# A graph kernel's first stage: the first row group loaded by halves, another order of mirrors, and 2 I added by GpSimd

### What is the reference?

```python
def adjacent_mat(adj):
    adj = adj + jnp.eye(adj.shape[0], dtype=adj.dtype)
    deg = jnp.sum(adj, axis=1)
    dinv = jnp.where(deg > 0, deg ** (-0.5), 0.0)
    return dinv[:, None] * adj * dinv[None, :]

h = relu(layernorm(x))
x = x + adj @ (adjacent_mat((adj + adj.T) * 0.5) @ h)
# then the second layer: masked attention on layernorm(x) with W_q, W_k, W_v
```

### What was edited?

Three things. The pairs (0, 1), (0, 2), (0, 3) are loaded and summed by halves: first two tile rows of all three, then the other two; the first quarter of x is loaded behind block (0, 0), its statistics are taken ahead of the first sums, and the scales of row group 0 come in two units. The mirrors follow a list of places, and the first products begin at place 14 instead of 20, with a gap of two places ahead of row 4. And TensorE transposes the diagonal tiles like all others; GpSimd adds 2 I to them in place behind the sums, while the row sums get the 2 from a constant column.

```diff
-LAG_M, LAG_X = 6, 20
+LAG_X = 14
-    PARTS = NQ + 1
+    PARTS = NQ + 2
+        HALF = QT // 2
+        ORDER = [(0, i) for i in range(QT)]
+        ORDER += [(q, HALF * w + i) for w in range(2) for q in range(1, NQ) for i in range(HALF)]
+        ORDER += [(q, i) for q in range(NQ, len(PAIRS)) for i in range(QT)]
+        MIRRORS = [(1, 4), (2, 5), (3, 6)]
+        MIRRORS += [(QT + i, 13 + i) for i in range(QT)] + [(2 * QT + i, 17 + i) for i in range(3)]
+        MIRRORS += [(NQ * QT + i, 19 + i) for i in range(1, QT)] + [(2 * QT + 3, 23)]
+        MIRRORS += [(3 * QT + i, 24 + i) for i in range(QT)]
+        MIRRORS += [(k, 8 + k) for k in range(5 * QT, 7 * QT)] + [(k, 7 + k) for k in range(7 * QT + 1, 9 * QT)]
+        MIRRORS += [(k, 6 + k) for k in range(9 * QT + 1, BATCHES)]
+        UNITS = [(0, HALF), (HALF, QT)] + [(QT * g, QT * g + QT) for g in range(1, NQ)]
+        def first_at(t):
+            return LAG_X + FIRST * t + (2 if t >= QT else 0)
...
-            for q, (g, h) in enumerate(PAIRS):
+            block_in(0, 0, 0)
+            sp.dma_start(H0[:, 0:QT, :], x_t[:, 0:QT, :]).then_inc(x_in0[0], 16)
+            for w in range(2):
+                for h in range(1, NQ):
+                    half_in(PAIRS.index((0, h)), h, w)
+            for q, (g, h) in list(enumerate(PAIRS))[NQ:]:
                 block_in(q, g, h)
...
-                    if c > t:
-                        last = nc.tensor.transpose(blk, S[:, c, t * P:(t + 1) * P], ident[:, :])
-                    else:
-                        if n == 0:
-                            pe.wait_ge(ident2_ready, 1)
-                        nc.tensor.matmul(blk, S[:, t, t * P:(t + 1) * P], ident[:, :], start=True, stop=False)
-                        last = nc.tensor.matmul(blk, ident2[:, :], ident[:, :], start=False, stop=True)
+                    last = nc.tensor.transpose(blk, S[:, c, t * P:(t + 1) * P], ident[:, :])
...
             def first_hi(t):
+                if t < QT:
+                    act.wait_ge(diag_done, t + 1)
                 if t % QT == 0:
-                    act.wait_ge(s_added, rows_added(t // QT))
-                    act.wait_ge(mirrored, rows_mirrored(t // QT))
+                    act.wait_ge(s_added, QT)
+                    act.wait_ge(mirrored, mirrors(t + QT - 1) + 1)
...
             s_hi(FIRST, 0)
+            act.wait_ge(diag_done, NT)
             s_hi(FIRST, 1)
...
-            nc.vector.memset(row_parts[:, :, :], 0.0).then_inc(parts_zero, 1)
+            nc.vector.memset(row_parts[:, :, 0:PARTS - 1], 0.0).then_inc(parts_zero, 1)
+            nc.vector.memset(row_parts[:, :, PARTS - 1], 2.0).then_inc(parts_zero, 1)
...
-            STATS_AT = (8, 20, 30, 34)
+            for t in range(QT):
+                stats0(t)
+            STATS_AT = (19, 30, 35)
...
+            def diagonal(t):
+                pool.wait_ge(s_added, diag_batch(t) + 1)
+                here = S[:, t, t * P:(t + 1) * P]
+                nc.gpsimd.tensor_tensor(here, here, ident2[:, :], ALU.add).then_inc(diag_done, 1)
...
             for g in range(NQ - 1):
                 for t in range(QT * g, QT * g + QT):
                     centred(t)
                 rstd_first(g)
-                degree_pow(g)
+                if g == 0:
+                    for t in range(QT):
+                        diagonal(t)
+                for u in range(len(UNITS)):
+                    if UNITS[u][0] // QT == g:
+                        degree_pow(u)
             centred(NT - 4)
             rstd_first(NQ - 1)
             centred(NT - 3)
+            degree_pow(len(UNITS) - 1)
             centred(NT - 2)
-            degree_pow(NQ - 1)
             centred(NT - 1)
+            for t in range(QT, NT):
+                diagonal(t)
```

More of the change, by code:

```diff
@@ L212, in build @@
         a_in = [sem(f"a_in{q}") for q in range(NQ * (NQ + 1) // 2)]
+        a_rest_in = [sem(f"a_rest_in{q}") for q in range(NQ)]
         x_in0 = [sem(f"x_in0_{g}") for g in range(NQ)]
@@ L229, in build @@
         t0_done, s_added, mirror_done, mirrored = (sem(k) for k in ("t0_done", "s_added", "mirror_done", "mirrored"))
-        ident2_ready, parts_zero = sem("ident2_ready"), sem("parts_zero")
+        ident2_ready, parts_zero, diag_done = sem("ident2_ready"), sem("parts_zero"), sem("diag_done")
         bn0_ready, mv0_ready, var0_ready, rstd0_ready = (
@@ L269, in build, with landed, pair_added @@
         BATCHES = QT * len(PAIRS)
+        HALF = QT // 2
+        ORDER = [(0, i) for i in range(QT)]
+        ORDER += [(q, HALF * w + i) for w in range(2) for q in range(1, NQ) for i in range(HALF)]
+        ORDER += [(q, i) for q in range(NQ, len(PAIRS)) for i in range(QT)]
         def batch(n):
-            (g, h), i = PAIRS[n // QT], n % QT
+            q, i = ORDER[n]
+            g, h = PAIRS[q]
             return QT * g + i, QT * h + i if g == h else QT * h, QT * h + QT
+        def landed(n):
+            q, i = ORDER[n]
+            g, h = PAIRS[q]
+            return (a_in[q] if g == h or g > 0 or i < HALF else a_rest_in[q]), (16 if g == h else 32)
+        def pair_added(q):
+            return max(n for n in range(BATCHES) if ORDER[n][0] == q) + 1
         def mirror_of(n):
@@ L279, in mirror_of, with diag_batch, unit, rows_added @@
             return QT * h + i, QT * g, QT * g + i if g == h else QT * g + QT
+        MIRRORS = [(1, 4), (2, 5), (3, 6)]
[4 more added lines that the diff above has]
+        MIRRORS += [(k, 6 + k) for k in range(9 * QT + 1, BATCHES)]
         def mirrors(n):
-            return n - sum(1 for q, (g, h) in enumerate(PAIRS) if g == h and QT * q < n)
+            return next(i for i, (k, slot) in enumerate(MIRRORS) if k == n)
+        def diag_batch(t):
+            return QT * own(t // QT) + t % QT
         def own(g):
             return PAIRS.index((g, g))
[L288 to L295, removed]
+        UNITS = [(0, HALF), (HALF, QT)] + [(QT * g, QT * g + QT) for g in range(1, NQ)]
+        def unit(t):
+            return next(u for u, (t0_, t1_) in enumerate(UNITS) if t0_ <= t < t1_)
+        def rows_added(u):
+            return max(n for n in range(BATCHES) if UNITS[u][0] <= batch(n)[0] < UNITS[u][1]) + 1
+        def rows_mirrored(u):
+            return 1 + max(mirrors(k) for k, slot in MIRRORS if mirror_of(k)[0] // QT == UNITS[u][0] // QT)
+        def mirrors_at(n):
+            return [k for k, slot in MIRRORS if slot == n]
+        def first_at(t):
+            return LAG_X + FIRST * t + (2 if t >= QT else 0)
+        SLOTS = first_at(NT - 1) + FIRST
         def three(pe_out, hi_l, lo_l, hi_r, lo_r, first, last):
@@ L315, in _, with half_in @@
                     sp.dma_start(w_tile(n, e), w_dram[:, e, :]).then_inc(w_in[e], 16)
-            for q, (g, h) in enumerate(PAIRS):
+            def half_in(q, h, w):
+                rows, cols_ = slice(HALF * w, HALF * w + HALF), slice(HALF * w * P, (HALF * w + HALF) * P)
+                sp.dma_start(S[:, rows, h * D:(h + 1) * D],
+                             adj[cols_, h * D:(h + 1) * D].rearrange("(t p) c -> p t c", p=P)).then_inc((a_in, a_rest_in)[w][q], 16)
+                sp.dma_start(S[:, QT * h:QT * h + QT, cols_],
+                             adj[h * D:(h + 1) * D, cols_].rearrange("(t p) c -> p t c", p=P)).then_inc((a_in, a_rest_in)[w][q], 16)
+            block_in(0, 0, 0)
[4 more added lines that the diff above has]
+            for q, (g, h) in list(enumerate(PAIRS))[NQ:]:
                 block_in(q, g, h)
@@ L469, in forward @@
                 t, c0_, c1_ = batch(n)
-                g, h = PAIRS[n // QT]
-                if n % QT == 0:
-                    pe.wait_ge(a_in[n // QT], 16 if g == h else 32)
+                pe.wait_ge(*landed(n))
                 if n >= 2:
@@ L487, in mirror @@
                 c, t0_, t1_ = mirror_of(n)
-                if t0_ == t1_:
-                    return
                 g, h = PAIRS[n // QT]
-                pe.wait_ge(s_added, n if g == h else n - n % QT + QT)
+                pe.wait_ge(s_added, n if g == h else pair_added(n // QT))
                 if mirrors(n) >= 2:
@@ L507, in first_tile @@
                     last.then_inc(ring_used, 1)
-            for n in range(LAG_X + FIRST * NT):
-                if LAG_M <= n < BATCHES + LAG_M:
-                    mirror(n - LAG_M)
+            for n in range(SLOTS):
+                for k in mirrors_at(n):
+                    mirror(k)
                 if n == LAG_X:
                     pe.wait_ge(m_ready, DT)
-                if n >= LAG_X:
-                    first_tile((n - LAG_X) // FIRST, (n - LAG_X) % FIRST)
+                for t in range(NT):
+                    if first_at(t) <= n < first_at(t) + FIRST:
+                        first_tile(t, n - first_at(t))
                 if n < BATCHES:
@@ L522, in phase1 @@
                 if isinstance(m, int) and m < FIRST + 2:
-                    pe.wait_ge(mirrored, MIRRORS)
+                    pe.wait_ge(mirrored, len(MIRRORS))
```

(67 more changed lines are left out.)

### What does the profiler show before the change?

One profiled execution on the slowest core, in us unless ns is written; L12 is line 12 of the kernel. 1 busy time (PEld: TensorE's weight loads), 2 busy tenths in 40 slices (PEclk: granted clock), 3 DMA queues, 4 the chain that ended last, 5 costly groups with the idle time before them and its releaser, 6 DMA issues.

```text
span 852.4 us, 11452 instructions
## 1 busy us (share of the span) xinstructions
PE 837.4 (98%) x3818; PEld 703.8 (83%) x3818; DVE 546.2 (64%) x1029; ACT 259.2 (30%) x512; POOL 91.2 (11%) x63
## 2 busy tenths in 40 slices
PE   7799999999999999999999999999999999999998
PEld 6787888888888888888899988888888888888886
DVE  2787433335678888888555676566664666566674
ACT  3555432222342222222213132322222222312242
POOL 0468000000012222222200000000000000000000
PEclk9999999999999999999999999999999999999999
DMA  9990000234076989995220365525555455515571
GB/s 340 386 385 26 0 1 14 59 96 114 15 149 133 169 169 170 169 169 117 70 92 0 53 145 122 108 61 122 122 108 100 82 119 120 123 68 120 123 109 50
DMA packets 180277, 100.11 MB, mean 117 GB/s; under 512 B 139152, under 2 KB 149136, under 8 KB 178064
## 3 DMA queue, kind: packets, MB, share of 16 engines
q1 hardware_dynamic: 171600, 95.71, 49.0%
q10 hardware_dynamic: 8640, 3.94, 1.9%
HBM read 69.47 MB, written 9.44 MB: 93 GB/s over the span
## 4 chain that ended last, share of the span: by engine, by line
PE 91%; SPq 4%; DMA 2%; DVE 2%; POOL 1%; issue 0%; ACTq 0%; ACT 0%
PE bank L301 30%; PE bank L299 30%; PE bank L300 30%; SPq L310 3%; DMA S<-in_adj 2%; POOL H L1449 1%; SPq L324 1%; DVE S L1014 0%; DVE bn L997 0%; SPq L315 0%; PE bank L496 0%; PE bank L478 0%; POOL dpow L1455 0%; DVE ring_lo L1036 0%; DVE G_lo L1041 0%
## 5 line engine op out<-in xcount | busy, mean ns | idle before, releaser
L299 PE MATMUL bank<-G_hi,ring_hi 128*128 128x512 f32 x256 | 101.9, 398 | 0.4 <-DVE G_lo L1041 0.4
L301 PE MATMUL bank<-G_hi,ring_lo 128*128 128x512 f32 x256 | 99.8, 390 | 0.0
L299 PE MATMUL bank<-U,ring_hi 128*128 128x512 f32 x256 | 99.7, 389 | 0.0
L300 PE MATMUL bank<-G_lo,ring_hi 128*128 128x512 f32 x256 | 99.7, 389 | 0.0
L301 PE MATMUL bank<-HT,q_T 128*128 128x512 f32 x256 | 99.6, 389 | 0.0
L299 PE MATMUL bank<-HT,q_T 128*128 128x512 f32 x256 | 99.6, 389 | 0.0
L300 PE MATMUL bank<-HT,q_T 128*128 128x512 f32 x256 | 99.6, 389 | 0.0
L300 PE MATMUL bank<-U,ring_hi 128*128 128x512 f32 x256 | 99.6, 389 | 0.0
L301 PE MATMUL bank<-U,ring_lo 128*128 128x512 f32 x256 | 99.6, 389 | 0.0
L299 PE MATMUL bank<-V,ring_hi 128*128 128x512 f32 x256 | 99.6, 389 | 0.0
L300 PE MATMUL bank<-V,ring_hi 128*128 128x512 f32 x256 | 99.6, 389 | 0.0
(11 more groups left out here) (141 smaller groups left out, 1473.0 us busy)
## 6 DMA issues: line engine op xcount, KB each, us to landing
S<-in_adj SPq DMA_DIRECT2D x16, 1024.0 KB, 14.4
prob<-in_adj SPq DMA_DIRECT2D x15, 1024.0 KB, 4.8
P_blk<-prob SPq DMA_DIRECT2D x60, 256.0 KB, 6.8
A_blk<-in_adj SPq DMA_DIRECT2D x56, 256.0 KB, 5.4
H<-in_x SPq DMA_DIRECT2D x4, 1024.0 KB, 14.5
x_in<-in_x SPq DMA_DIRECT2D x16, 256.0 KB, 2.6
x_scratch<-x_out SPq DMA_DIRECT2D x16, 256.0 KB, 2.0
x_in<-x_scratch SPq DMA_DIRECT2D x16, 256.0 KB, 2.7
```

What stands on the lines that cost most here:

```text
L299: nc.tensor.matmul(pe_out, hi_l, hi_r, start=first, stop=False)
L300: nc.tensor.matmul(pe_out, hi_l, lo_r, start=False, stop=False)
L301: return nc.tensor.matmul(pe_out, lo_l, hi_r, start=False, stop=last)
```

### What were the times without the change?

| what | value |
|---|---|
| time, median of 3 runs | 854.54 us (854.35 to 855.77) |
| time of the profiled execution | 854.23 us |
| its span | 852.4 us |
| TensorE busy | 837.4 us (98%) |
| VectorE, ScalarE, GpSimd busy | 546.2, 259.2, 91.2 us |
| VectorE's addition of a forward batch (L1014), up to 70 us | x37, mean 617 ns |
| VectorE's statistics of x (L997), up to 70 us | x15, mean 688 ns |
| GpSimd's centring of x (L1449), up to 70 us | x12, mean 2068 ns |
| clock of TensorE | full, in all slices |
| DMA up to 64 us | 380 to 392 GB/s, then next to nothing until 100 us |

### What did the forecast say?

TensorE was taken as the bound, 98% busy, with VectorE as full from 40 us on. Nothing before block (1, 3) lands, 1.2 us in the next 16 places and 2.7 us behind sum to 3.9 us: 850.6 us, range 849.0 to 852.6.

### What happened to the run time?

The edit hardly moved the run time (-0.42%).

The kernel after takes 851.3 us (median of 5 runs, 850.87 to 851.61), against 854.54 us before (5 runs, 854.35 to 857.11). The ratio is 0.9958, with a 95% interval of 0.9948 to 0.9969: 3.2 us less. The profiled execution took 851.3 us, its span is 849.5 us (before 852.4). TensorE is busy 834.3 us (before 837.4), GpSimd 101.4 (before 91.2).

A forecast was written before the change was run, and what follows sets the result against it.

The forecast's parts named there:

- Nothing gained before the arrival of the last block of pair (1, 3): Up to 47.6 us, when this block lands in both kernels: earlier savings count only as about 6 first products already done.
- From there to the last forward batch, 1.2 us gained: Next 16 places: 14 products instead of 16, 8 cheaper diagonals, TensorE 4 us less; VectorE has little slack, so 1.2 us.
- Behind the last forward batch, four products fewer, 2.7 us: Behind those 16 places: 4 first products fewer are left, 2.7 us, on the path as TensorE runs without a gap.
- the idle 2.0 and 1.7 us in the stretches from 24 to 40 us: TensorE from 24 to 40 us: idles 2.0 and 1.7 us waiting for adjacency blocks; from 40 us on hardly idles.
- most of TensorE's 5.3 us on the diagonals would turn into idle time: 16 diagonal blocks on TensorE: 0.33 us less each, 5.3 us in all; what exceeds the 3.9 us sum becomes idle time.
- The feared way to a slower kernel: First product waits for GpSimd's row 0 scale, some 6 us behind the sums; transposes wait, end 857 us; slower: 0.04.

### Why was the prediction nearly right, and where it was not?

The main cause of the 3.2 us is that TensorE does four first products more before the last transposes of the first stage are through, in gaps in which it had waited: for the matrix, for VectorE's sums, and for ScalarE's copies of mirrors. With all of the change but its early first products, the kernel took 853.6 us instead of 851.3, TensorE was busy 12.6 us instead of 15.4 between 32 and 48 us, and 29.95 us instead of 27.34 passed between the end of the last forward batch and the end of VectorE's work for the first products. The forecast was 850.6 us, 3.9 us less than before, in three terms.

1. Nothing gained before the arrival of the last block of pair (1, 3): right in that this transfer still decides, and that neither the cheaper diagonals nor the early start of the first row group show in time there. Wrong was the sentence that it lands at 47.6 us whatever was done before, since the bytes stay the same. The bytes stayed, their rows did not: the halves of the partner blocks have rows of 1 KB instead of 2 KB, and the rate fell from 387 to 367 GB/s between 16 and 32 us. The batch that waits for this block began at 49.58 us instead of 47.64, 1.9 us later. By the windows, 20 GB/s less over 16 us is 0.3 MB or 0.8 us, and 316 instead of 324 GB/s in the first 16 us another 0.3 us, together 1.1 us. The rest is within what traces with the same loads differ by: in three with the blocks loaded as before the batch began at 47.64, 48.03 and 48.48 us, in four with halves at 49.01, 49.15, 49.47 and 49.58, which is 1.25 us later in the mean. With whole partner blocks the rate was 387 GB/s again and the batch did not wait for the block.

2. From there to the last forward batch, 1.2 us gained, since TensorE gets 4 us lighter but VectorE has little slack: this term is the one mis-sized. The stretch went from 24.6 to 22.0 us, a gain of 2.6 us. VectorE's busy time, 7.79 of 8 us, was read as if it set the pace, but in the kernel before TensorE was busy 24.45 of the 24.63 us of this stretch and waited for no sum there; it may run two batches ahead of the sums. In the kernel after VectorE does hold the stretch up, but little: with statistics over a quarter of the columns for the last 8 row tiles, the stretch shrank by 0.4 us more and the kernel by 0.7 us (850.59 us). Part of the 2.6 us is the late start of the stretch, and the split between this term and the first is known only to the half microsecond or so by which such traces differ. Both misses together, 1.9 us lost and 2.6 gained, left 0.7 us, near the 1.2 us forecast. That the forecast came so close is in part luck: two misses of opposite sign.

3. Behind the last forward batch, four products fewer, 2.7 us: right. 2.2 us were seen between the two traces, with one mirror more standing behind (0.44 us), and 2.6 us with the early start alone taken back. One thing helped that the forecast did not name: in the kernel before, TensorE waited 0.4 us at 83.2 us for rows that hung on GpSimd's last power. The change also puts that power one centring earlier in GpSimd's queue, and no such wait is left; what this is worth alone was not run.

One reading was wrong and did no harm: the forecast took the idle 2.0 and 1.7 us in the stretches from 24 to 40 us as waits for the adjacency. From 32 to 40 us TensorE waited for no transfer, but 1.3 us for ScalarE's copies and 0.4 us for VectorE's sums. The gap was there to be filled all the same.

That most of TensorE's 5.3 us on the diagonals would turn into idle time was right too. With only the diagonals changed (TensorE transposes them, GpSimd adds 2 I) the kernel took 854.2 us against 854.74, and with everything but that the change took 851.84 us against 851.3: 0.5 us either way, of which the interval of the first does not exclude nothing at all. Half of the 5.3 us falls before the transfer that decides; of the 2.65 us behind it, 1.7 to 1.8 us came through up to the last forward batch, and most of that went again: with only the diagonals changed, TensorE waited 1.1 us behind it for scaled rows where the kernel before waited 0.4.

The feared way to a slower kernel, that the first product waits 6 us for the scale of row 0, did not occur. GpSimd's four early additions took 1.7 us in all, the power behind them started 0.6 us late for want of VectorE's degrees, and TensorE idled 1.7 us ahead of place 12 for data, not for the scale; its first product ran at 32.40 us.

### What carries over to other kernels?

A stage whose engine waits for data early and is full later gains from work that is moved into the early gap, here about the work that then no longer stands behind the last of the data (2.6 us for four products of 0.68 us); taking work off the engine instead gains only what no neighbour holds back, here 0.5 of 5.3 us. When a transfer is cut into halves across its rows' length, the bytes stay and the rate does not: look at the row length that is left before calling an arrival fixed. Before naming what a gap waited for, ask the trace: half of the early gap here was not the transfers. And where a queue is buffered by two, an almost full neighbour is not yet the bound: compare when the fast engine leaves the last batch, not when the slow one has done with it.

### What did the runs show of the hardware?

TensorE's clock fell in the profiled execution of the kernel after, which it did not in that of the kernel before. Windows of 1 us of the kernel after (length, busy us and instructions of TensorE, its weight loads, VectorE, ScalarE and GpSimd, granted clock, DMA share, GB/s):

```profile
28.00:29.00 1.00, 0.00 (x0) 0.00 (x0) 0.86 (x5) 0.00 (x0) 0.60 (x1) 1.00 1.05 374
29.00:30.00 1.00, 0.48 (x4) 0.42 (x4) 0.64 (x3) 0.94 (x2) 0.00 (x0) 1.00 1.07 364
30.00:31.00 1.00, 1.00 (x7) 0.89 (x6) 1.00 (x4) 0.31 (x1) 0.00 (x0) 0.68 1.10 358
31.00:32.00 1.00, 1.00 (x7) 1.00 (x6) 0.33 (x2) 0.69 (x2) 0.00 (x0) 0.50 1.06 382
32.00:33.00 1.00, 1.00 (x6) 0.91 (x5) 0.99 (x3) 0.21 (x1) 0.00 (x0) 0.50 1.10 395
33.00:34.00 1.00, 1.00 (x5) 0.73 (x4) 0.31 (x1) 1.00 (x3) 0.00 (x0) 0.62 1.01 360
34.00:35.00 1.00, 1.00 (x10) 0.96 (x9) 0.48 (x1) 0.21 (x2) 0.00 (x0) 1.00 1.05 387
```

From 19.13 us on TensorE had done nothing but transposes, with a gap of 1.72 us up to 29.52 us. Then the clock went to half, the lower level of 1.2 GHz, and came back to full before 34 us, behind the first product. It does not fall in every execution: of the five of this kernel three had a mean clock of 1.0, and of those of the kernel before, whose mean clock was mostly 1.0 or 0.999, a few had 0.998 or 0.997. It cost the kernel after no time that can be seen: executions at a mean clock of 0.998 took 850.87 and 851.3 us, those at 1.0 took 851.19 to 851.61; the batch that waits for its transfer begins 15 us later. In the kernel after with its partner blocks loaded whole, with a gap of 2.93 us, it did matter: 852.36 and 852.29 us at 0.994 and 0.993, 850.84 to 851.29 us at 0.998.

The kernel before with only the diagonals changed (TensorE transposes them, GpSimd adds 2 I) ran nothing but transposes from 20.29 to 41.17 us, with gaps up to 1.36 us, at full clock. Windows of it:

```profile
24.00:32.00 8.00, 5.75 (x46) 4.96 (x47) 7.11 (x23) 3.48 (x12) 3.42 (x2) 1.00 1.05 386
32.00:40.00 8.00, 5.54 (x48) 4.86 (x45) 6.61 (x21) 4.39 (x13) 6.48 (x5) 1.00 1.05 387
```

The Trainium skill, page "TensorE: Matmul & The Clock Gate", section "Part 4: PE-mode transpose", says that transposes do not count as activity in the way that other matmuls do and do not bring up the full clock. These windows do not agree: transposes alone held the full clock for 20 us; and the kernel after, with transposes alone and a longer gap, shows it falling. Which of the two, gap or kind of work, decides is open.

GpSimd's addition of a 128 x 128 tile took 0.43 us each for the first four (1.71 us) and 0.59 us each for the last twelve (7.11 us from 84.69 us on), far ahead of where they are needed.
